# Split-precision expert products, ordered by term instead of by chunk

**Profile.** One profiled execution on the slowest core, in us unless ns is written; L12 is line 12 of the kernel. 1 busy time (PEld: TensorE's weight loads), 2 busy tenths in 40 slices (PEclk: granted clock), 3 DMA queues, 4 the chain that ended last, 5 costly groups with the idle time before them and its releaser, 6 DMA issues. The chain is left out here.

```text
span 1118.3 us, 15391 instructions
## 1 busy us (share of the span) xinstructions
PE 799.5 (71%) x3948; PEld 610.0 (55%) x3949; DVE 917.1 (82%) x971; ACT 525.4 (47%) x858; POOL 452.7 (40%) x352
## 2 busy tenths in 40 slices
PE   1018859778999589949849769889834667678765
PEld 1017637557676477849749658778722333333332
DVE  6999994986831189989989979999926999999885
ACT  3335533323211344543534525454314888888884
POOL 3863313413257442453271554464044444552210
PEclk9999879889999899978969869999956799998998
DMA  3327662320034835544553555564157344431111
GB/s 119 99 78 240 231 216 76 132 85 1 20 123 170 281 118 173 192 130 165 185 157 134 176 169 166 169 211 157 39 191 185 74 97 103 104 91 42 38 38 38
DMA packets 66217, 145.81 MB, mean 130 GB/s; under 512 B 7731, under 2 KB 7731, under 8 KB 65907
## 3 DMA queue, kind: packets, MB, share of 16 engines
q1 hardware_dynamic: 56438, 120.02, 32.2%
q0 software_dynamic: 9728, 25.17, 8.8%
HBM read 103.75 MB, written 41.42 MB: 130 GB/s over the span
## 5 line engine op out<-in xcount | busy, mean ns | idle before, releaser
L1081 PE MATMUL ps<-wuh,ah 128*128 x376 | 138.1, 367 | 68.6 <-POOL wul L844 65.0
L844 POOL TENSOR_TENSOR wul<-rawu,wuh 128x704 f32 (+1 forms) x64 | 117.1, 1859 | 124.0 <-ACT wuh L887 124.0
L1081 PE MATMUL ps<-wul,ah 128*128 x376 | 131.2, 349 | 0.0
L1081 PE MATMUL ps<-wuh,al 128*128 x376 | 131.0, 348 | 0.0
L1081 PEld LDWEIGHTS ps<-wuh,ah 128*128 128x128 f32 x376 | 79.5, 211 | 78.8 <-issue 78.6
L848 POOL TENSOR_TENSOR wdl<-rawd,wdh 128x512 f32 (+3 forms) x48 | 68.5, 1454 | 95.1 <-ACT wdh L895 95.1
L1411 PE MATMUL ps_i<-wq,xqT 128*128 128x512 bf16 x256 | 76.1, 464 | 35.8 <-DVE pre L1358 34.7
L917 ACT ACTIVATE gatev<-ps 128x352 f32<-128x352 f32 x47 | 21.6, 460 | 130.5 <-DVE piece L1008 59.3
L1081 PEld LDWEIGHTS ps<-wul,ah 128*128 128x128 f32 x376 | 79.6, 212 | 0.1
L648 PE MATMUL ps_u<-xh,s13h 128*128 128x512 f32 (+1 forms) x192 | 79.6, 415 | 0.0
L1081 PEld LDWEIGHTS ps<-wuh,al 128*128 128x128 f32 x376 | 79.4, 211 | 0.0
(11 more groups left out here) (214 smaller groups left out, 2400.6 us busy)
## 6 DMA issues: line engine op xcount, KB each, us to landing
rawu<-w SPq DMA_DIRECT2D x64, 352.0 KB, 4.1
rows_in<-xslots SPq DMA_DIRECT2D x47, 256.0 KB, 3.5
yslots<-y_sb SPq DMA_DIRECT2D x47, 256.0 KB, 2.4
xslots<-zero SPq DMA_DIRECT2D x9, 1280.0 KB, 6.9
k_in<-kT SPq DMA_DIRECT2D x32, 256.0 KB, 3.0
raw<-wp SPq DMA_DIRECT2D x16, 512.0 KB, 4.7
rawd<-w SPq DMA_DIRECT2D x32, 256.0 KB, 4.4
piece<-wp SPq DMA_DIRECT2D x16, 512.0 KB, 5.2
```

Of the source, the lines that this page charges most:

```text
L844: pool.tensor_tensor(buffer(wul, n, j), rawu[:, j], f32(buffer(wuh, n, j)), ALU.subtract).then_inc(s["pool_lo"], 1)
L1081: last = pe.matmul(ps[:, p, 0:F], l_[:, p, c], r_, start=(c == 0 and k == 0), stop=(c == CK - 1 and k == 2))
```

**Old kernel.**

| | before |
|---|---|
| time, median of 3 runs | 1123.96 us (1123.3 to 1126.18) |
| the profiled execution: time, span | 1120.05 us, 1118.3 us |
| busy TensorE, VectorE, ScalarE, GpSimd | 799.5, 917.1, 525.4, 452.7 us |
| expert stage, first to last up matmul | 381.4 to 804.2 us |
| 380 to 780 us: VectorE busy, TensorE busy | 364.9 of 400, 319.8 of 400 us |
| mean granted TensorE clock | 0.893 of full speed |

**Reference program.**

```python
def _swiglu(t, wa, wb, wo):
    h = jax.nn.silu(t @ wa.T) * (t @ wb.T)
    return h @ wo.T
...
for e in range(N_EXPERTS):                 # 16; DIM = 512, INTER = 352
    w_e = jnp.sum(jnp.where(indices == e, weights, 0.0), axis=-1)
    y = y + _swiglu(t, w1[e], w3[e], w2[e]) * w_e[:, None]
z = _swiglu(t, sw1, sw3, sw2)
```

**Patch.**

`up` first runs, for all four chunks, the four products with the weights' high halves, waiting for ScalarE's high half of each chunk; then the two products of each chunk with the low halves, waiting for GpSimd's. `down` waits for all high halves, runs both products with them for its three chunks, and then the three products with the low halves, each after a wait of its own. The count of matmuls and what they add are the same; the sums are taken in another order.

```diff
 def up(i, p, n):
     pe.wait_ge(s["a_lo"], i + 1)
     for c in range(CK):
+        pe.wait_ge(s["wu_hi"], NU * n + c + 1)
+        for l_ in (ah, al):
+            for w, ps in enumerate((ps_1, ps_3)):
+                pe.matmul(ps[:, p, 0:F], l_[:, p, c], buffer(wuh, n, c)[:, w * F:(w + 1) * F],
+                          start=(c == 0 and l_ is ah), stop=False)
+    for c in range(CK):
         pe.wait_ge(*lo_count(n, c))
         for w, ps in enumerate((ps_1, ps_3)):
-            hi, lo = (buffer(v, n, c)[:, w * F:(w + 1) * F] for v in (wuh, wul))
-            for k, (l_, r_) in enumerate(((ah, hi), (ah, lo), (al, hi))):
-                last = pe.matmul(ps[:, p, 0:F], l_[:, p, c], r_, start=(c == 0 and k == 0),
-                                 stop=(c == CK - 1 and k == 2))
+            last = pe.matmul(ps[:, p, 0:F], ah[:, p, c], buffer(wul, n, c)[:, w * F:(w + 1) * F],
+                             start=False, stop=c == CK - 1)
     last.then_inc(s["up_done"], 1)
 
 def down(i, p, n):
     pe.wait_ge(s["b_lo"], i + 1)
-    pe.wait_ge(s["pool_lo"], NG * n + NG)
+    pe.wait_ge(s["wd_hi"], ND * n + ND)
     if not is_first(i):
         pe.wait_ge(s["y_evicted"], i)
     for f in range(FT):
         r = rows(f)
-        hi, lo = (buffer(v, n, f)[0:r] for v in (wdh, wdl))
-        for k, (l_, r_) in enumerate(((bh, hi), (bh, lo), (bl, hi))):
-            last = pe.matmul(ps_o[:], l_[0:r, p, f], r_, start=(f == 0 and k == 0),
-                             stop=(f == FT - 1 and k == 2))
+        for l_ in (bh, bl):
+            pe.matmul(ps_o[:], l_[0:r, p, f], buffer(wdh, n, f)[0:r], start=(f == 0 and l_ is bh), stop=False)
+    for f in range(FT):
+        r = rows(f)
+        pe.wait_ge(s["pool_lo"], NG * n + NU + f + 1)
+        last = pe.matmul(ps_o[:], bh[0:r, p, f], buffer(wdl, n, f)[0:r], start=False, stop=f == FT - 1)
     last.then_inc(s["down_done"], 1)
```

**Predicted.** VectorE was taken as close to the bound from 381 to 815 us. Of its gate waits, 21.4 - 5.64 = 15.8 us could go; a little over half, 8.5 us, gave 1124.0 - 8.5 = 1115.5 us, range 1106 to 1125.

**Outcome.** New time over old: 1.0044, so close to no change.

| | before | after |
|---|---|---|
| median, 20 runs each | 1121.56 us | 1125.18 us |
| range | 1113.82 to 1126.43 us | 1120.92 to 1132.02 us |
| ratio to before, 95% interval | | 1.0044, 1.0023 to 1.0064 |
| the profiled execution: time, span | 1120.05, 1118.3 us | 1121.59, 1119.9 us |
| last up product of block 0 to that of block 46, in the profile | 416.96 us | 419.38 us |

The change made the kernel slower by 0.44%, about 4.9 us, which is the difference of the means (1121.1 and 1126.0 us); the medians differ by 3.6 us. The profiled pair differs by less, 1.5 us, but the expert stage is 2.4 us longer in it (the last row), and both loss and gain can be read there.

The account below looks back on a forecast made before the run.

Parts of the forecast that it names:

- VectorE is close to the bound: From 381 to 815 us, VectorE's only long gap is 21.4 us, in 8 waits, ahead of the gate product.
- TensorE's wait mostly hidden: At one turn of expert, only some 1.4 us of TensorE's 11.04 us wait for low halves reach the end.
- the turn that the forecast read: Turn of expert at block 29: last low half at 668.14 us, gate to move from 670.78 to about 669.4.
- the gap of 1.36 us: VectorE's wait ahead of the gate product at block 29, which the new order was to close.
- the only long ones: From 381 to 815 us, VectorE was said to have no long gap but the 21.4 us ahead of the gate.
- a little over half of 15.8 us: Expected gain in VectorE's waits ahead of the gate: 8.5 us of at most 15.8, as other delays hold some.
- the one of 5.64 us: VectorE's gap at 654.73 us, behind a tanh after two high-half copies that waited for weights; excluded from the gain.
- a term for the start: At block 29's up layer, TensorE starts 2.35 us earlier, waiting only for the activations' low half, ready at 661.08.
- The stated way to end slower, address instructions: Weight addresses computed for each of 24 products add 1.25 us a block, 15 us if a quarter pass on; slower: 0.12.

**Why the prediction was wrong.**

The forecast was 1115.5 us (1106 to 1125), faster by 8.5 us than the 1124.0 us then known for the kernel before, because TensorE would no longer wait for the weights' low halves before its first product. Measured over 20 runs each, the kernel went from 1121.56 to 1125.18 us, slower by 0.44% (0.23 to 0.64).

**Main cause.** Starting the up layer early costs more than it wins. At a turn of expert it leaves TensorE with eight products that come in pairs as GpSimd finishes its four subtractions, 1.64 us apart. In that time the granted clock is 0.50, and the down layer behind runs at 0.43 us a product instead of 0.23. From GpSimd's last low half to the end of the next up layer, the three places where two new experts follow each other took 25.5 us before and 29.7 us after, 4.2 us more.

That the early start carries the loss is shown by time: with that one start put back behind the first low half and everything else of the change kept, the kernel took 1119.04 us, ratio 0.9996 (0.9974 to 1.0017) to before, while the new up layer alone took 1124.97 us, 1.0027 (1.0005 to 1.0049), on the same chip. That half clock makes the turns longer is shown inside two of them: with the early start kept and small products filling the wait, the clock stayed at 1.00 and the same stretch took 7.8 us, against 9.2 and 9.8 us with the branches that select the filler and no filler in them.

How much of the 4.9 us of the whole kernel is due to the clock stays open. In the third place the filler ran out 4.25 us before the first low half and the clock fell to 0.50; and that filler brought stops of its own (1158 us in all). And with the start put back in the double turns alone, the three places were back at 25.9 us with the clock at 1.00, but the kernel still took 0.50% more than before, only 0.16% less than with the same branches and the early start everywhere. Either the early start costs in the other turns too, or the branches added for that run do; neither was tested.

**That VectorE is close to the bound, and TensorE's wait mostly hidden: right.** TensorE's wait for low halves fell from 65.0 to 48.4 us, and VectorE's gap ahead of the gate by no more than 2.9 us, from 21.4 to 18.5. At the turn that the forecast read, the gap of 1.36 us went to 0.36. It called the gaps ahead of the gate the only long ones of VectorE there; one wait of 7.7 us for a load, at 385 us, was another, and the change left it as it was.

**That a little over half of 15.8 us would be won: the step that failed first.** The 15.8 us were all of VectorE's waits ahead of the gate (21.4 us) less the one of 5.64 us that the forecast had read. That one ended with a tanh that ScalarE ran behind high-half copies waiting for a weight load, which the order of products doesn't touch. Two more of the waits, of 4.46 and 3.81 us, end in the same way in the kernel before, each behind a copy that waited for a weight load (DMA rawu<-w). The tanh began at 495.62 and 575.42, 3.0 and 3.3 us after the up layer had ended:

```profile
494.04 1.68 ACT L887 ACTIVATE wuh<-rawu 128x704 f32 x2 [0.31 <-DMA rawu<-w]
...
496.10 0.52 DVE L962 SCALAR_TENSOR_TENSOR gatev<-gatev,ps 128x352 f32<-128x352 f32 x1 [4.46 <-ACT gatev L917]
...
572.99 2.52 ACT L887 ACTIVATE wuh<-rawu 128x704 f32 x3 [0.71 <-DMA rawu<-w]
...
575.89 0.52 DVE L962 SCALAR_TENSOR_TENSOR gatev<-gatev,ps 128x352 f32<-128x352 f32 x1 [3.81 <-ACT gatev L917]
```

So the rows of before left at most 21.4 - 13.9 = 7.5 us, not 15.8. After the change the three were 3.69, 4.01 and 4.92 us, and all of VectorE's waits ahead of the gate had shrunk by 2.9 us. And the end of an up layer is set by GpSimd's last low half in either order: after it, one pair is left instead of seven products, worth 0.33 us at block 21, the second of two blocks with new experts, where the pair at half clock eats most of the gain. There VectorE could have used 0.77 us, its whole wait ahead of the gate, and no more: its own operation on the ratio, 0.74 us at the median, took 6.86 us, from 581.38 to 588.24, beside GpSimd's subtractions from 581.11 to 587.69. The Trainium skill says in "SBUF — State Buffer", section "SBUF: two separate sides", that a VectorE operation with two SBUF inputs and a GpSimd operation that reads SBUF take a shared port pair exclusively, whichever starts first. The trace agrees: GpSimd started first, and VectorE's operation ended 0.55 us after the last of GpSimd's four.

**What was left out: the clock.** The sum had a term for the start and none for the rate at which TensorE runs afterwards. The profile ahead of the forecast had a mean granted clock of 0.893, and in the same trace a turn's burst begins at 0.29 us a product and ends at 0.16, so that TensorE's speed depends on what it did before could be read there. Packing its work densely behind the wait was worth more than starting early: VectorE's wait for the activations' next rows, which stand behind the down layer, grew from 4.4 to 9.8 us, more than the gate gap had shrunk.

**The stated way to end slower, address instructions: wrong.** They were to cost up to 1.25 us a block if the new loops computed an address for each of 24 products. They don't: the instructions of 46 and 32 ns that compute it stand 376 times each in the trace before and in the trace after. An undisturbed up layer went from 4.09 to 4.13 us, 0.04 us over 24 products, and the kernel with the start put back has the same loops and is no slower than before. The kernel did end slower, but not for this reason.

**Open.** The new down layer alone took 1122.65 us, 1.0018 (1.0003 to 1.0033) to before, with hardly longer turns in its trace (25.8 us against 25.5) and no reason found.

**What to carry to other kernels.**

If a stage ends with the last piece of another engine's work, starting the rest early wins only what is left to do behind that piece; count that, not the wait that disappears. Look at what TensorE does between the early part and the last piece: a few products strung along a slow producer leave its clock at half, and the next layers pay. Here one dense burst begun at the first piece was as fast as the kernel before, and where dense work reached through the wait the turns were the fastest (7.8 us against 8.1 to 8.8 before). And read every wait of a group before the group's total goes into a sum: three of the eight here, 13.9 of 21.4 us, had nothing to do with the change.

**What the runs showed of the hardware that was not expected.**

- With pairs of 352-column products every 1.64 us, behind an idle stretch (3.66 us at block 21), the granted clock stood at 0.50 and was still 0.50 to 0.59 over the 4.3 to 4.5 us of the down layer behind. With one continuous burst of 24 products from an idle engine, in the kernel before, it was back at 1.00 after 4.2 to 6.2 us of it.
- Six small products in each gap of the pairs did not hold the clock at 1.00 through block 13, the second of two blocks with new experts (it fell at 510.3 us, with gaps of 0.3 to 0.5 us left), though they did through block 21, another such block; ten did in both. At block 29, the third such place, even the larger number did not, after 4.25 us without work ahead of the first low half.
- With the longest of the programs TensorE stood up to 4.64 us between two instructions with no wait on record, in blocks that ran none of the added products, and the kernel took 3.35% more than before. The profile of that kernel has 79 packets of instructions (1.29 MB) where the others have 24 to 33, 46 of them between 478 and 815 us.
